# Feed-forward weight loads issued by SyncE in place of ScalarE

## The edit

Three groups of loads, the gate and up weights in `emit_gate_up` and the down weights in `emit_down`, are issued from SyncE's list in place of ScalarE's. Their waits, buffers, sizes and places in the order of emission stay the same.

```diff
@@ emit_gate_up
             for ds in range(8):
-                lg = b.dma("scalar", f"qWG{wsl}",
+                lg = b.dma("sync", f"qWG{wsl}",
                            mk("dma_start", out=wgb[wsl][:, ds * 512:(ds + 1) * 512],
...
             for ds in range(8):
-                lu = b.dma("scalar", f"qWU{wsl}",
+                lu = b.dma("sync", f"qWU{wsl}",
                            mk("dma_start", out=wub[wsl][:, ds * 512:(ds + 1) * 512],
...
@@ emit_down
-            ld = b.dma("scalar", f"qWD{wsl}",
+            ld = b.dma("sync", f"qWD{wsl}",
                        mk("dma_start", out=wdb[wsl],
                           in_=s_wd2t[ic * 128:(ic + 1) * 128, :]),
                        waits=w)
```

## What the kernel has to compute

```python
def _act_quant(x):                    # per token
    scale = 127.0 / jnp.clip(jnp.max(jnp.abs(x), axis=-1, keepdims=True), 1e-05)
    return jnp.clip(jnp.round(x * scale), -128.0, 127.0) / scale
def _bitlinear(x, w):
    return jnp.einsum('bsi,oi->bso', _act_quant(x), _weight_quant(w))

x = x + attn(layernorm(x))            # x: (4, 4096, 1024)
h = layernorm(x)
gate = silu(_bitlinear(h, w_gate))    # w_gate, w_up: (4096, 1024)
up = _bitlinear(h, w_up)
out = x + _bitlinear(gate * up, w_down)   # w_down: (1024, 4096)
```

## The kernel as it stood

| | |
|---|---|
| time, median of 2 runs | 3969.07 us (3947.82 to 3990.31) |
| profiled execution: own time, span of its slowest core | 3955.04 us, 3953.5 us |
| TensorE matmul busy | 961.9 us (24%) |
| VectorE busy | 1587.4 us (40%) |
| ScalarE busy | 279.3 us (7%) |
| DMA queue q10: packets, MB | 327168, 276.94 |
| DMA queue q1: packets, MB | 143874, 62.95 |

### One profiled run, no edit

The page is one execution under the profiler, slowest core; times in us unless marked ns, Lnnn a source line. Parts: engine busy times, 40 slices in busy tenths (PEclk is TensorE's granted clock), DMA queues, the critical chain, the costliest instruction groups (busy, mean ns, idle before and its releaser), DMA issues.

```text
span 3953.5 us, 23223 instructions; the slowest of 8 cores (3893.5 to 3953.5 us)
## 1 busy us (share of the span) xinstructions
PE 961.9 (24%) x3852; PEld 442.8 (11%) x3852; DVE 1587.4 (40%) x3100; ACT 279.3 (7%) x378; POOL 273.4 (7%) x424
## 2 busy tenths in 40 slices
PE   1212200000000021000000461263066604563165
PEld 1212200000000000000000220121022201221022
DVE  5554533333333314334577326624802273125700
ACT  0000000000000000000000121122102210121100
POOL 1111110000000003333100000000000000000000
PEclk9999999999999975555555785587598857776598
DMA  4544443334433335875211330221173204521165
GB/s 118 144 125 141 132 151 119 103 100 113 110 94 89 90 83 125 193 171 133 83 40 50 89 93 33 72 85 53 36 172 91 85 21 107 144 89 44 58 165 146
DMA packets 487118, 404.31 MB, mean 102 GB/s; under 512 B 252481, under 2 KB 424513, under 8 KB 484930
## 3 DMA queue, kind: packets, MB, share of 16 engines
q10 hardware_dynamic: 327168, 276.94, 26.1%
q1 hardware_dynamic: 143874, 62.95, 7.1%
q0 software_dynamic: 15936, 62.93, 4.3%
HBM read 251.67 MB, written 96.47 MB: 88 GB/s over the span
## 4 chain that ended last, share of the span: by engine, by line
DVE 30%; DMA 29%; PE 17%; ACTq 11%; issue 8%; POOL 2%; DVEq 1%; ACT 1%; SPq 1%; POOLq 0%
PE pb L35 17%; DVE AR L35 14%; ACTq L35 11%; DVE p0scr L35 7%; DMA AR<-s_wd2t 5%; DMA wstg<-w_down 4%; DMA wstg<-w_up 4%; DVE svec L35 3%; DMA wstg<-w_gate 3%; DMA AR<-s_wu 2%; DMA AR<-s_wg 2%; DMA AR<-s_wu2t 2%; DVE p0f L35 2%; POOL AR L35 2%; DVE qi L35 1%
## 5 line engine op out<-in xcount | busy, mean ns | idle before, releaser
L35 PE MATMUL pb<-AR 128*128 128x512 bf16 (+1 forms) x3072 | 806.6, 417 | 1621.5 <-DMA AR<-s_wg2t 1048.8
L35 DVE TENSOR_TENSOR AR<-AR 128x1024 f16<-128x1024 f16 (+2 forms) x464 | 295.6, 637 | 683.2 <-ACT AR L35 571.7
L35 PEld LDWEIGHTS pb<-AR 128*128 128x128 bf16 (+1 forms) x3072 | 315.8, 104 | 2112.9 <-issue 1827.6
L35 DVE TENSOR_SCALAR p0scr<-wstg,tcols 128x1024 bf16<-128x1024 f32 x192 | 144.6, 753 | 522.8 <-DMA wstg<-w_down 188.0
L35 PE MATMUL pb<-ones_cf,xstage 128*128 128x1 f32 x512 | 113.4, 351 | 397.5 <-DVE xstage L35 397.5
L35 DVE SCALAR_TENSOR_TENSOR p0f<-wstg 128x512 f32<-128x512 f32 x192 | 133.0, 692 | 133.4 <-DMA wstg<-w_up 41.8
L35 DVE SCALAR_TENSOR_TENSOR AR<-pb,a2d,AR 128x512 f32<-128x512 f32 x32 | 24.0, 751 | 375.6 <-PE pb L35 347.6
L35 PEld LDWEIGHTS pb<-ones_cf,xstage 128*128 128x128 f32 x512 | 111.6, 330 | 399.3 <-issue 399.3
L35 DVE TENSOR_SCALAR AR<-AR 128x1024 f16<-128x1024 f16 x320 | 136.7, 427 | 35.0 <-DVE AR L35 1.4
L35 DVE TENSOR_REDUCE svec<-AR 128x1 f32<-128x512 f16 (+1 forms) x160 | 126.8, 793 | 27.5 <-DMA AR<-s_x 10.0
L35 ACT ACTIVATE AR<-pb,a1g 128x512 f16<-128x512 f32 x128 | 88.2, 689 | 653.9 <-PE pb L35 649.1
(11 more groups left out here) (107 smaller groups left out, 731.2 us busy)
## 6 DMA issues: line engine op xcount, KB each, us to landing
wstg<-w_gate ACTq DMA_DIRECT2D x256, 128.0 KB, 2.5
wstg<-w_up ACTq DMA_DIRECT2D x256, 128.0 KB, 2.7
wstg<-w_down ACTq DMA_DIRECT2D x256, 128.0 KB, 2.9
AR<-s_wg2t ACTq DMA_DIRECT2D x256, 128.0 KB, 2.7
AR<-s_wu2t ACTq DMA_DIRECT2D x256, 128.0 KB, 3.2
AR<-s_wd2t ACTq DMA_DIRECT2D x128, 256.0 KB, 3.0
AR<-x_full POOLq DMA_DIRECT2D x64, 256.0 KB, 4.4
AR<-s_x SPq DMA_DIRECT2D x64, 256.0 KB, 3.5
```

What stands on the lines that cost most here:

```text
L35: return getattr(E, meth)(*args, **kw)
```

## Timing with the edit

The kernel now needs 13.6% less time.

The changed kernel takes 3427.78 us (median of 11 runs, 3396.09 to 3450.49) against 3964.67 us (10 runs, 3939.61 to 3993.03): a ratio of 0.8639, 95% interval [0.8599, 0.8679], or 537 us less. The ratio compares runs in the fast state alone, so it differs a little from that of the two medians. The profiled execution took 3420.91 us, the span of its slowest core is 3419.4 us.

A forecast was written before the change was run, and what follows sets the result against it. In the feed-forward part TensorE was held up by weight loads issued late, not by slow transfers. Gains of 224 + 291 + 12 less 25 made about 500 us off 3955 us: 3455 us, range 3390 to 3560 us.

The forecast's parts named there:

- The chunk gaps in gate_up: Inside the four gate_ups, weight loads run a chunk ahead, so 28 idle gaps of 8 us close: 224 us gained.
- 12 us at the start of gate_up 1: Gate_up 1's first chunk is loaded under quant2 0, gaining about 12 us; the rest of the 138 us gap stays.
- Downs 0, 1 and 2 under quant2: Downs 0 to 2 need only older products and run under quant2 1 to 3: 3 x 97 = 291 us gained.
- 99 us fits under 135 us: TensorE's 99 us in a down was to fit in its 135 us idle time during quant2.
- What was given back: Loads behind transposes: some 5 us more on each start of gate_up 2 and 3, perhaps 15 us in down 3.
- The way to a slower kernel: Transposes and down loads alternate in one queue, 6.6 us a step for 3.1: 450 us lost, 4180 us in all.

## Looking back

### Why the prediction was right

The main cause of the 537 us is when the loads start. Three kernels with plain loads in place of all transposing ones show it: the kernel before took 3902.09 us, the changed kernel 3379.03 us, and the changed kernel with its loads made to wait for the ScalarE operation that used to stand ahead of them 3914.98 us. By themselves the engine and the queue made no difference beyond the noise, some 40 us. The gate and up loads moved ahead within ScalarE's own list gave 178 us; the down loads were not moved so, and for them the run with the added wait alone shows the cause. The Trainium skill (DMA: Bandwidth & Descriptors, Issuing engines are not separate DMA queues) says that DMAs from several engines run on the same 16 DMA engines and that issuing from several saves only the sequencer's time; the run with the added wait fits this, with a ratio of 0.9856 to the kernel before where the kernel before with plain loads had 0.9858.

**The time**, 3455 us in a range of 3390 to 3560, was met by 3427.78 us. The sum had about 500 us, the spans give 534 us. That it came so near is in part luck: the stretches with gate_ups gave 291.6 us where the forecast had 224 + 12 = 236, the other stretches 243.0 us where it had 291 less the 25 to be given back, 266.

**The chunk gaps in gate_up, 28 x 8 = 224 us and 12 us at the start of gate_up 1**: the mechanism, loads that run a chunk ahead, was right, the size too small. With the gate and up loads alone on SyncE (plain loads) the gain was 269 us; in the changed kernel the stretches with gate_ups give 291.6 us. The term left out what an idle gap does to the matmuls behind it. Busy time in stretches before (stretch: us, busy time of TensorE and of the other engines, granted clock, DMA share, GB/s), gate_up 2 as a whole and then one chunk of gate_up 1 in two pieces; the granted clock is the share of its full 2.4 GHz that TensorE was given:

```profile
2975.00:3161.70 186.70, 130.53 (x512) 52.76 (x512) 39.38 (x93) 43.44 (x63) 0.00 (x0) 0.83 0.28 81
2584.10:2587.60 3.50, 3.50 (x8) 0.92 (x8) 0.00 (x0) 0.00 (x0) 0.00 (x0) 0.50 0.65 185
2588.00:2600.00 12.00, 12.00 (x56) 5.37 (x54) 3.81 (x9) 4.63 (x7) 0.00 (x0) 0.98 0.00 0
```

and after, gate_up 2 as a whole and its inner part:

```profile
2749.90:2863.30 113.40, 113.36 (x513) 50.81 (x514) 39.36 (x93) 43.31 (x63) 0.00 (x0) 0.98 0.48 143
2760.00:2860.00 100.00, 100.00 (x465) 45.40 (x464) 36.81 (x87) 39.75 (x58) 0.00 (x0) 1.00 0.46 136
```

After 8 us of idle time the first 8 matmuls of a chunk ran at a granted clock of 0.50, that is 1.2 GHz (0.44 us each), the next 56 at 0.98, nearly 2.4 GHz (0.21 us each). In the inner part of gate_up 2 after, which has no gaps, the clock was 1.00. Of the 73 us that gate_up 2 gained, 186.70 - 130.53 = 56 us are idle time, the 7 x 8 us of the forecast, and 130.53 - 113.36 = 17 us are matmuls that run faster; four gate_ups make some 68 us of it, an estimate. Over the whole span TensorE's busy time fell from 961.9 to 884.2 us. The 12 us are there as well, 138.03 us of waiting before gate_up 1 having become 125.90 us. The Trainium skill (TensorE: Matmul & The Clock Gate, Part 1: The HAM clock gate) puts it so: "the default state is throttled, and activity releases the throttle"; the rows agree, 0.50 behind a gap of 8 us and 1.00 without one.

**Downs 0, 1 and 2 under quant2, 3 x 97 = 291 us**: the mechanism, downs that run while the next block is quantized, was right, the size too large. With the down loads alone on SyncE (plain loads) the gain was 255 us; in the changed kernel the three stretches give 243.0 us, about 81 us each. The step that was off is "99 us fits under 135 us": the down does fit, but the 135 us are TensorE's idle time and not the length of quant2, which is what stays on the path. Before, down 0's loads were issued at 2852.56 us, as soon as ScalarE had taken up its last scaling, and VectorE was at work on quant2 for another 14 us. (A scaling waits for the third of the 12 VectorE operations of the round before it, `prev_g2` in the code, not for all of them as the description of the kernel has it.) Timeline of ScalarE, VectorE and the queues from the end of quant2 1 to gate_up 2's start, before:

```profile
2852.44 1.15 ACT L35 ACTIVATE AR<-AR,s2c 128x1024 f16<-128x1024 f16 x1 [7.09 <-DVE AR L35]
2852.56 25.50 ACTq L35 DMA_DIRECT2D AR<-s_wd2t  x9
...
2865.70 0.69 DVE L35 TENSOR_TENSOR AR<-AR 128x1024 f16<-128x1024 f16 x1
...
2945.47 3.87 ACTq L35 DMA_DIRECT2D AR<-s_wg2t  x8
...
2955.04 3.33 DVE L35 SCALAR_TENSOR_TENSOR AR<-pb,a2d,AR 128x512 f32<-128x512 f32 x4 [88.65 <-PE pb L35]
```

and after:

```profile
2721.96 0.69 DVE L35 TENSOR_TENSOR AR<-AR 128x1024 f16<-128x1024 f16 x1
2722.78 3.33 DVE L35 SCALAR_TENSOR_TENSOR AR<-pb,a2d,AR 128x512 f32<-128x512 f32 x4
...
2724.48 2.64 SPq L35 DMA_DIRECT2D AR<-s_x  x4
...
2727.26 13.70 SPq L35 DMA_TRANSPOSE AR<-s_xq  x8
...
2741.07 4.12 SPq L35 DMA_DIRECT2D AR<-s_wg2t  x8
```

VectorE ended quant2 1 at 2955.04 - 88.65 = 2866.39 us before, 146.2 us after gate_up 1's last matmul (2720.21 us), and at 2722.65 us after, again 146.2 us behind it (2576.5 us). So 135.5 + 99 = 234.5 us became 146.2 us: 88 us a block, not 97. VectorE's quant2 now sets the pace there.

**What was given back**: 5 us on the start of gate_up 2 and of gate_up 3, and perhaps 15 us in down 3. The first was right in kind: the gate loads stand behind 13.70 us of issues of transposing loads, where before they were issued at 2945.47 us, with down 0 still running. The start came 27.3 us after VectorE's quant2 (2722.65 to 2749.94 us) in place of 20.4 us after down 0, so 7 us; for gate_up 3, read in the same way, 25.8 us took the place of 20.35, so 5 us. By the code and the rows, most of these 27 us is the same mechanism once more: in SyncE's list the transposes stand behind loads of the residual `s_x` (row at 2724.48 us), which wait for VectorE's evictions of down 0, and these VectorE takes up only after quant2. What it would give to issue them elsewhere was not measured. The second did not happen: down 3 took 90.7 us before and 89.0 us after. The way to a slower kernel, 4180 us with transposes and down loads in one queue taking turns at 6.6 us a step, did not happen either: down 0, with both in SyncE's list, took 91 us after (2576.5 to 2667.6 us), 2.8 us a step, where it took 99 us before. (Its 4180 us start from the 3969 us of the median; from the 3955 us of the forecast they would be 4165.)

### What to carry to other kernels

In this kernel a load whose buffer was free still started no earlier than everything ahead of it in its issuer's list; to prefetch, put it where nothing ahead waits for what it should run beside, either in the list of an engine with no such work, or earlier in the same list (with the gate and up loads a chunk ahead in ScalarE's own list, 178 of the 269 us came that SyncE's list gave). Size the gain by the stage that comes to limit, here VectorE's 146 us and not the 135 us for which TensorE idled, and count with each closed gap what the matmuls behind it gain in clock (17 of the 73 us in gate_up 2). Look also at what now stands ahead of the loads in the new list: the transposes there cost 5 to 7 us per block.

### What was not expected of the hardware

A short gap cost clock at some times and not at others. With the loads a chunk ahead in ScalarE's list, 64 matmuls took 13.97 us, 0.22 us each, at a granted clock of 1.00 right after 2.89 us of idle time, but 15.66 us at 0.89 after 2.60 us. In 9 of the 28 gaps inside the gate_ups (2.42 to 4.53 us) the matmuls behind ran slower, and the length of the gap does not separate them; why is open. Behind 8 us of idle time the first 8 ran at 0.50.

One queue held long rows of mixed loads without loss in this kernel: from SyncE alone transposes landed in 3.2 us, down loads in 2.8, up loads in 2.9 and gate loads in 2.8, where with ScalarE and SyncE sharing them it was 3.6, 3.0, 3.2 and 2.7 us.
